# TensorE's fillers in the opening and in the last FFN of a macaron block, a quarter of one ReLU moved, and two GpSimd tasks reordered

### Which function is being tuned?

```python
def ffn(x):                                   # x: layer-normed, in groups of 32 tokens
    logits = einsum('bntd,des->bntes', grouped, Wc) + bc + tie
    perm = (logits == max(logits, over the 32 tokens))
    permuted = einsum('bntd,bntes->bnesd', grouped, perm)
    inner = relu(einsum('bnesd,esdf->bnesf', permuted, W1) + b1)
    out = einsum('bnesf,esdf->bnesd', inner, W2) + b2
    return einsum('bnesd,bntes->bntd', out, perm)
x = x + 0.5 * ffn(layernorm(x))
x = x + attention(layernorm(x))
x = x + 0.5 * ffn(layernorm(x))
```

### What does the change do?

In the first FFN one wide product (512 columns) and twenty narrow ones (32 columns) stand in place of three wide ones. In the last FFN the two products behind the logits are gone, and one is left of the three ahead of the first gather; of its first ReLU block ACT takes two sets and DVE two, where it was three and one. On GpSimd the zeroing of `hb2` moves ahead of the work on the null keys, and the making of `wl` becomes a function of its own that waits for DVE's last ReLU of the first FFN.

```diff
+def keep_clock_short(nc, ident, out, products):
+
+    for _ in range(products):
+        nc.tensor.matmul(out, ident[:, :], ident[:, 0:32], start=True, stop=True)
...
-    by_act = lambda j: NS if opening and j == 2 else NS - 1
+    by_act = lambda j: NS if opening and j == 2 else NS - 2 if not opening and j == 0 else NS - 1
...
                 opening["gpsimd_later"](pool)
+                pool.wait_ge(h_by["dve"], sum(by_act(j) < NS for j in range(INNER_STEPS)))
+                opening["gpsimd_weights"](pool)
...
             if opening:
-                keep_clock_wide(nc, ident, ps[7][:, :], 3)
+                keep_clock_wide(nc, ident, ps[7][:, :], 1)
+                keep_clock_short(nc, ident, ps[7][:, 0:32], 20)
             keep_clock(nc, ident, ps[7][:, 0:P], 2 if opening else 4)
...
-            keep_clock(nc, ident, ps[7][:, 0:P], 2)
+            if opening:
+                keep_clock(nc, ident, ps[7][:, 0:P], 2)
...
             chosen(0)
-            keep_clock(nc, ident, ps[7][:, 0:P], 3)
+            keep_clock(nc, ident, ps[7][:, 0:P], 3 if opening else 1)
             gather(0)
...
             nc.gpsimd.memset(hb1[:, NE // 2:, :, :], 0.0).then_inc(hb_zeroed, 1)
-
+            nc.gpsimd.memset(hb2[:, :, :, :], 0.0)
...
+
+        def split_low(pool):
             for n, pairs in enumerate((slice(0, HALF), slice(HALF, HP + 1))):
                 pool.wait_ge(qkv_high, n + 1)
                 nc.gpsimd.tensor_tensor(wl[:, pairs, :, :], w_all[:, pairs, :, :], wh[:, pairs, :, :].bitcast(F32), ALU.subtract)
-            nc.gpsimd.memset(hb2[:, :, :, :], 0.0)
...
             "gpsimd_later": make_attention_constants,
+            "gpsimd_weights": split_low,
```

### Where does the old version spend its time?

One profiled execution on the slowest core, in us unless ns is written; L12 is line 12 of the kernel. 1 busy time (PEld: TensorE's weight loads), 2 busy tenths in 40 slices (PEclk: granted clock), 3 DMA queues, 4 the chain that ended last, 5 costly groups with the idle time before them and its releaser, 6 DMA issues. The chain is left out here.

```text
span 248.3 us, 7313 instructions; the slowest of 8 cores (245.6 to 248.3 us)
## 1 busy us (share of the span) xinstructions
PE 230.9 (93%) x2777; PEld 202.0 (81%) x2777; DVE 184.0 (74%) x501; ACT 157.7 (63%) x409; POOL 104.2 (42%) x270
## 2 busy tenths in 40 slices
PE   6785999897988999999999999999999999977995
PEld 2475988797968979989988989988978888766894
DVE  3574468477688699989879799788989799265443
ACT  2544482655639959948949948948948858343421
POOL 7583177503568474672338138559046001010000
PEclk9999799889799999999999999999999999999999
DMA  7892790000000000000000000000000000000001
GB/s 151 263 301 90 243 293 12 1 3 0 0 0 3 4 1 3 1 3 0 3 4 0 0 4 0 4 4 0 3 0 3 0 3 4 3 1 1 5 3 42
DMA packets 3363, 9.04 MB, mean 36 GB/s; under 512 B 512, under 2 KB 2432, under 8 KB 3072
## 3 DMA queue, kind: packets, MB, share of 16 engines
q1 hardware_dynamic: 3328, 8.58, 11.6%
HBM read 8.31 MB, written 0.26 MB: 35 GB/s over the span
## 5 line engine op out<-in xcount | busy, mean ns | idle before, releaser
L1089 ACT ACTIVATE a_prob<-a_prob,a_neg_max 128x1024 f32<-128x1024 f32 (+3 forms) x64 | 53.3, 838 | 25.3 <-DVE a_neg_max L1211 25.2
L1211 DVE CUSTOM_DVE_ANT_0 a_prob<-a_ring,dist,a_null_min 128x512 f32<-128x512 f32 (+1 forms) x64 | 44.7, 740 | 8.0 <-PE a_ring L939 7.5
L947 PE MATMUL a_ring<-ident,a_prob 128*128 128x128 f32 x320 | 42.9, 275 | 0.7 <-ACT a_vectors L1110 0.7
L965 PE MATMUL a_outT<-a_probT,a_v 128*64 128x128 f32 x640 | 38.9, 275 | 0.0
L947 PEld LDWEIGHTS a_ring<-ident,a_prob 128*128 128x128 f32 x320 | 35.5, 140 | 3.7 <-issue 2.6
L965 PEld LDWEIGHTS a_outT<-a_probT,a_v 128*64 128x64 f32 x640 | 34.6, 137 | 4.2 <-issue 3.2
L1082 ACT COPY a_probT<-a_ring 128x512 f32<-128x512 f32 (+1 forms) x56 | 27.7, 558 | 4.1 <-PE a_ring L947 3.9
L824 POOL TENSOR_TENSOR a_unit<-a_vectors,a_rnorm 128x512 f32<-128x512 f32 x22 | 22.5, 1044 | 13.5 <-DVEq L1264 12.5
L854 POOL TENSOR_TENSOR a_square<-a_vectors 128x512 f32<-128x512 f32 x21 | 22.4, 1082 | 10.2 <-DVE a_probT L1197 4.7
L996 PE MATMUL a_ring<-wh,a_xh 128*128 128x256 f32 (+2 forms) x72 | 24.7, 344 | 0.0
L1197 DVE COPY a_probT<-a_ring 128x512 f32<-128x512 f32 (+1 forms) x40 | 22.2, 577 | 3.3 <-PE a_ring L947 3.2
(11 more groups left out here) (180 smaller groups left out, 463.9 us busy)
## 6 DMA issues: line engine op xcount, KB each, us to landing
w<-in_W SPq DMA_DIRECT2D x2, 2048.0 KB, 13.7
w_all<-in_w_qkv SPq DMA_DIRECT2D x1, 960.0 KB, 8.0
w_all<-in_w_qkv SPq DMA_DIRECT2D x1, 768.0 KB, 5.2
x<-in_x SPq DMA_DIRECT2D x2, 256.0 KB, 3.5
wo<-in_w_out SPq DMA_DIRECT2D x1, 512.0 KB, 8.9
wqT<-in_w_qT SPq DMA_DIRECT2D x1, 512.0 KB, 9.7
dist<-in_dist SPq DMA_DIRECT2D x1, 512.0 KB, 11.3
out_x<-x SPq DMA_DIRECT2D x2, 128.0 KB, 1.8
```

The costliest lines, as they stand in the source:

```text
L947: ins = nc.tensor.transpose(bank[:, P * (j % 4):P * (j % 4) + P], prob[t][:, h, P * j:P * j + P], ident[:, :])
L965: ins = nc.tensor.matmul(outT[own[h], P * t:P * t + P], v[pair % 3][:, j, own[h]], probT[t][:, h, P * j:P * j + P], start=(j == 0), stop=( ...
L1089: nc.scalar.activation(p, p, ACT.Exp, bias=neg_max[a][:, t, h:h + 1], scale=-1.0, accum_out=row_sum[a][:, t, h:h + 1]).then_inc(exp_done[t ...
L1211: nc.vector.tensor_tensor_reduce(out=prob[t][:, h, first:end], in0=bank[:, 0:end - first], in1=dist[:, N - wide(t) + first:N - wide(t) + e ...
```

### How long did it take before?

| | |
|---|---|
| time, median of 3 runs | 251.07 us (250.65 to 251.1) |
| the profiled execution's own time | 250.04 us |
| its span, slowest of the 8 cores (core 6) | 248.3 us |
| spans of all cores | 245.6 to 248.3 us |
| PE busy | 230.9 us (93%), 2777 records |
| DVE, ACT, POOL busy | 184.0, 157.7, 104.2 us |
| chain that ended last, by line | PE f_ps L287 3%, PE f_ps L270 1%, PE f_ps L321 1%, ... |

### What happened to the run time?

The edit cost 4.1% of the run time.

The changed kernel takes 260.78 us (median of 4 runs, 260.41 to 261.44) against 250.86 us (250.4 to 251.1) for the kernel before in the same comparison: ratio 1.0409, 95% interval 1.0375 to 1.0443, so 4% slower. The profiled execution took 260.6 us. Forecast were 252.6 us and a range of 250.6 to 254.0: the direction was right, the size was not.

What follows compares the result with a forecast made beforehand. The prediction took TensorE to set the pace in the opening, its fillers on the path to the attention. It summed 251.07 + 2.2 (opening) - 0.65 (last FFN) = 252.6 us, range 250.6 to 254.0.

Steps and rivals of the forecast that it cites:

- The opening is on the path: Opening: TensorE sets the pace, the transposes of z following the fillers at 8.46 us without idle time, so fillers are on the path.
- A narrow record costs what its weight load costs: Opening: each narrow record still loads 128x128 weights, so takes 0.11 us fast or 0.22 us at the slow level.
- The rise comes at about 7 us whatever the fillers are: Opening: TensorE's clock rises near 7 us as on core 6 before; transposes start near 10.9 to 11.0, 2.2 us lost.
- an earlier rise: Opening: if TensorE's clock rises before 7 us, the transposes of z start at about 9.8 us.
- The moved stalls can only help: TensorE's instruction stall, moved by the record count, appears only as a possible gain of 1.5 us or more; not in the sum.
- The last FFN gains 0.65 us, 0.35 from fewer fillers and 0.3 from the ReLU: Last FFN: fillers of 0.45 and 0.67 us on the chain count 0.35 us; one 0.32 us ReLU leaving ACT gives 0.3.
- The GpSimd reordering costs nothing: GpSimd: its reordering lies beside the path and counts 0.
- The way to the other side: Stall and half-speed W2 products (3.58 us) leave the path, returning 1.5 us or more; 250.4 with early rise; faster 0.15.

### Why the prediction had the direction and not the size

The main cause of the 4% is the forty filler records of 32 columns in the opening: without them, and nothing else different, the kernel took 250.59 us, ratio 1.0036 to the kernel before, in place of 260.78 us and 1.0409. They cost in two ways. One is that they do not bring TensorE's clock up, so that they, the fillers behind them and on some cores most of the first FFN run at the slow level: with the forty at 128 columns each, and nothing else different, the kernel took 254.74 us, ratio 1.0217, so being narrow costs 1.9%, some 4.8 us. The other is there at any width, their own time and the stalls that they move: with three wide products in the opening the ratio was 0.9970, so forty records of 128 columns in place of four of 512 cost 2.5%, some 6 us. Put where TensorE was already fast, the narrow ones took 4.55 us in place of 8.58 and let the clock fall behind them on all eight cores, from 1.00 to 0.50 in the granted clock. The forecast held 2.2 us for both ways together.

**The opening is on the path.** The prediction said so because the transposes of z followed the fillers with no idle time. Right: the transposes moved from 8.46 to 14.71 us on the slowest core, and the span grew with them.

**A narrow record costs what its weight load costs.** The prediction put 0.11 us for a record at the fast level and 0.22 at the slow one, however few its columns. Right: 4.55 / 40 = 0.11 us and 8.58 / 40 = 0.21 us. (Its 0.89 us for a wide record at the slow level was a mean with some faster ones in it; two of them took 1.87 us to the next record, not 1.7.)

**The rise comes at about 7 us whatever the fillers are.** This is the step that failed, and the larger part of the miss on the slowest core. The prediction took the moment of the rise from the kernel before, where six records of 512 columns had brought it, and gave it to records of another shape; the prediction named this as a condition ("if it comes there again") and asked only about an earlier rise, never about a later one. No row of the kernel before showed TensorE rising on narrow records. The rise came not once before 14.7 us on any core, and on the slowest after 23 us. Instead of 2.2 us the transposes lost 6.25, and the stretch behind them, which I had taken as unchanged, lost 3.60 more.

By the Trainium skill, page "TensorE: Matmul & The Clock Gate", section "Part 1: The HAM clock gate", the default state is throttled and activity releases the throttle, and "The HW doesn't count instructions". The traces agree that the number of records is not what matters: the same number of wider ones rose. The same section says that what is issued after a first stretch of sustained matmuls runs at 2.4 GHz; on core 3 of the changed kernel PE was busy without a gap from 2.17 to 15.8 us and still slow, so here the measurement decides, and an unbroken row of records was not enough. What the chip measures in them these runs do not show.

**The moved stalls can only help.** This step failed too. The sum put the stalls of TensorE's instructions at nothing, and they stood only in the way to a faster kernel. With the forty at 128 columns the clock rose as the prediction had assumed and the transposes started at 10.2 to 11.1 us, close to its 9.8 to 11.0. Its arithmetic for the opening was right, then; yet that kernel took 1.0217 times the kernel before, which is 256.3 us beside 250.86, above the range. On its slowest core 2.60 us came from the later transposes and 1.50 us from longer stretches behind the first product with W1, in the first FFN and in the last, each with a stall that the profile puts down to nothing; the attention gave 0.29 us back. So the range would have been missed with the rise in time as well.

**The last FFN gains 0.65 us, 0.35 from fewer fillers and 0.3 from the ReLU.** The mechanism was right and the sizes nearly so: with the opening put back the stretch was 0.57 us shorter (20.64 against 21.21 us), 0.25 of it ahead of the first gather, where the fillers are, and 0.31 between there and the first product with W2, where the ReLU is; the kernel took 248.80 us, ratio 0.9970. In the whole change the gain was given back, and 0.57 us more on the slowest core. A stall of 0.65 to 0.92 us, for which the profile names no releaser, stands inside the first products with W2 of that FFN on all eight cores, where the kernel before has none. Its place is set by the number of TensorE's records ahead of it. Counted from the first one of the program, the wait stands behind record 2571 on all eight cores of all four kernels with the forty records: with eight records left of the sixteen, in the changed kernel and with forty of 128 columns; with twelve left, when the three wide products were put back and the kernel so had four records more ahead; at the first of the sixteen, as 1.6 to 1.9 us behind ACT, in the kernel before with the opening alone exchanged, which has eight more. In the three kernels without the forty that record falls elsewhere, and no stall shows there. That the stall is a fetch of instructions was not tried.

**The GpSimd reordering costs nothing.** It stood in the kernel that took 248.80 us, so it cost nothing that shows; alone it was not timed.

**The way to the other side.** The prediction gave it 250.4 us: the stall of TensorE's instructions and the slow products with W2 behind it would leave the path. Half of that came about: in the kernel before the stall stands behind record 219 on all eight cores, inside the first products with W1; in the changed kernel none is left there, and the W2 products behind it take 2.02 us in place of 3.58. But on six cores a stall of 0.7 to 3.2 us appeared behind record 472, in the last group of products with W2, and where it was longer than 2 us the transposes behind it took 3.9 to 4.5 us in place of 2.84. So the stretch from the first W1 product to the attention became 0.63 us longer on the slowest core.

### What carries over to other kernels?

A filler meant to raise or hold TensorE's clock has to be seen doing so in a trace with its own shape: fillers of 512 and of 128 columns brought the rise here, fillers of 32 columns on 128x128 weights did not, and they lost it where it had been reached, although PE was busy all the time. Do not carry the moment of a rise from one kind of record to another; where it is in doubt, sum both cases, since the slow one also nearly doubles the products behind the fillers (1.10 us became 2.05). And a change in the number of instructions moves the engine's own stalls onto other work, which here turned a gain of 0.57 us into a loss of the same size: count the records ahead of a stall in the trace, and see which work has that number after the change.

### What did the runs show of the hardware that I had not expected?

- The granted clock of the profile reads 1.00 in the opening while the records go at half speed, so the records' own spacing has to be read. Core 3 of the changed kernel, busy times by stretch (columns: stretch, length, PE, PEld, DVE, ACT, POOL busy, granted clock, DMA share, GB/s):

```profile
8.00:12.00 4.00, 4.00 (x20) 4.00 (x21) 0.60 (x2) 0.31 (x2) 0.64 (x1) 1.00 0.95 270
16.00:20.00 4.00, 2.90 (x6) 1.39 (x6) 1.26 (x2) 1.51 (x4) 2.31 (x11) 1.00 0.96 316
```

  Twenty narrow records in 4 us are 0.20 us each, at a granted clock of 1.00. After the clock had once risen and fallen, with the narrow records moved behind the wide ones, the same column read 0.50.
- The absence of two wide fillers cost less than the slow level behind it suggests: with one wide product alone the first FFN ran slow until some 13 to 18 us, and the kernel took 250.59 us (ratio 1.0036) against 248.80 (0.9970) with three. One wide product and forty narrow records made it 260.78 (1.0409).
- Cores that run the same program parted by 7.6 us in span (251.3 to 258.9 us), where they had lain within 2.7 us. After the same slow opening each rose at a moment of its own, and their first products with W1 started at 26.3 to 29.7 us; the stalls behind that spread them further, to 48.2 to 54.8 us at the start of the attention.
- A stall of TensorE that names no releaser keeps its place in the count of records and not in the work: behind record 219 in the kernel before, 472 in the changed one, 2571 in all four kernels with the forty records.
